# Background weight tiles in a mixer and feed-forward kernel: scaled on ScalarE, clipped one place later on VectorE

## The chip, the cores and the metric

The kernel runs on the 8 cores of one Trainium2 chip. Each core runs the same program on its own share of the tokens, with its own copy of the weights in memory, and no core waits for another. The time is that of the slowest core, in microseconds of the device. The engines of a core are TensorE (PE, matrix products into PSUM banks), VectorE (DVE), ScalarE (ACT), GpSimd (POOL) and SyncE (SP), which here only issues transfers. Each works off its own queue in order and waits for the others by semaphores.

## What is computed

One layer: a gated-slot-attention mixer and a feed-forward part with quantized weights, both from the same normalized input, added to the input. The feed-forward weights are rounded to -1, 0 or +1 times their mean magnitude, and this rounding is what the changed lines do:

```python
def _weight_quant(w):
    scale = 1.0 / jnp.clip(jnp.mean(jnp.abs(w)), 1e-05)
    wq = jnp.clip(jnp.round(w * scale), -1.0, 1.0) / scale
    return w + jax.lax.stop_gradient(wq - w)
...
xn = _layernorm(x, axis=-1)
x = x + _L0_attn_ref(xn, ...) + _L0_ffn_ref(xn, w_gate, w_up, w_down)
```

In `_L0_ffn_ref` the activations are rounded to 8 bits per row, gate and up are products of 1024 by 4096, and down is one of 4096 by 1024. The mixer projects q, k, v and f, runs two recurrences over time with a softmax between them, and ends in a normalization and the product with Wo.

## The kernel before

**Four parts follow each other on a core.** First a forget-gate pass over the 16 row blocks ahead of the core's own (`wf`, `xnTa`, up to about 150 us). Then a state pass, twice 16 blocks (`wk`, `wv`; `kv,wall` products summed in four banks, up to 303 us), at whose ends `STf` is copied out of PSUM, half by ACT and half by DVE. Then the mixer over the core's own 16 blocks of 128 rows, from about 337 us, one turn of the loop at line 1193 for each s (here called a step). Then the feed-forward part from 953 us, which reads the rounded weights from memory.

**Background tiles.** The weights have to be scaled and rounded before the feed-forward part. This is done tile by tile (128 by 1024, f32, 512 KB) beside the first three parts. The list `jobs` holds 200 tiles in this order: 8 of Wo, 32 sums of gate, 32 sums of up, 32 roundings of gate, 32 sums of down, 32 roundings of up, 32 roundings of down. `bg(n)` works off the next n: it writes their instructions into the queues at that place of the program, so places set the order on every engine. The first 76 tiles lie in the first two parts, 124 in steps 0 to 13. Nine places for tiles stand in the second half of each step: one behind the casts `s2_cast`, one behind `ov_el(c, 1)`, one behind `K_(f, 1)`, one behind `Q_(f, 0)`, two behind `Q_(f, 1)`, two behind `V_(f, 0)` and one behind `V_(f, 1)`.

**What a tile costs.** A sum is one instruction, on DVE in the first parts (line 417), on ACT in the mixer (`job_sum`, line 422). A rounding (`job_quant`) is two on DVE: multiply by `wsc` and convert to 8-bit integers `stI` (which rounds), then clip to -1 and 1 into 8-bit floats `stB`. The tile `stB` then goes to `gu_s` or `wd_s` in memory. There are three buffers `stg`, two `stI`, two `stB`. `bg_load` issues the load of a tile on SP as soon as the tile three before has left its buffer; in the queue it stands behind the store of that tile. SP also issues the transposes (`xnTb<-xnb`) and the loads of `xin`.

**A step.** In the order of the code, for block c with f = c + 1 and w = c - 1: `F_(f, 0)`, `AT_(c)` (product, then `b_at` on DVE), `gram(w)`, `F_(f, 1)`, `ok_pe`, `ok_dv` (`b_ok`, `nmax`), `up` 0 to 7 (state update `STf` on DVE), `ok_ex` (exponentials on ACT), `qt_dv`, `Wo_pe` and `Wo_el` (output product, `b_wo` on ACT), `GS_pe`, `GS_el` (gates), `own_stats` (statistics of block s + 2), `BT_` (`b_bt`), `ov_pe`, `ov_el`, `K_(f)`, `Q_(f)`, `KT_(f)` (transposed keys, copied to `b_kt` by DVE), `V_(f)`. The next step's `b_at` on DVE therefore stands behind the last tile of this step.

Of the kernel before, what the change touches and what calls it, by code (L numbers as in the profile page):

```python
# [10 lines left out]
FP8 = mybir.dt.float8e4  # L11
I8 = mybir.dt.int8
# [97 lines left out]
def build_nc():  # L110
# [24 lines left out]
    with es:  # L135
        keys = ["pe", "dv", "sc", "gp"]
        slots = {}
        for n in (["x0", "x1", "t0", "t1", "st0", "st1", "st2", "qs0", "qs1",
# [104 lines left out]
        stg = [at("stg%d" % i, 1024, F32, ST0 + i * 4096) for i in range(3)]  # L243
        stI = [at("stI%d" % i, 1024, I8, ST0 + 12288 + i * 1024) for i in range(2)]
        stB = [at("stB%d" % i, 1024, FP8, ST0 + 14336 + i * 1024) for i in range(2)]

# [125 lines left out]
        stg_tok = [None] * 3  # L372
        stI_tok = [None] * 2
# [24 lines left out]
        loads = []  # L398
        bgn = {"job": 0, "q": 0}

        def bg_load():
            k = len(loads)
            if k == len(jobs):
                return
            kind, m, j = jobs[k]
            src = ap_wo[j * 128:(j + 1) * 128, :] if kind == "wo" else tile_src(m, j)
            loads.append(dma("st%d" % (k % 3), sp, stg[k % 3], src, stg_tok[k % 3]))
# [29 lines left out]
        def job_scale2(m):  # L437
# [5 lines left out]
            t = ts(dv, mean, bk.ap[:, 0:1], 1.0 / (INNER * D), ALU.mult, p,  # L443
                   s2=1e-5, op1=ALU.max)
# [3 lines left out]
        def job_quant(m, j, b, t):  # L448
            q = bgn["q"] % 2
            bgn["q"] += 1  # L450
            tk = ts(dv, stI[q], stg[b], wsc[:, 4 + m:5 + m], ALU.mult, t, wsc_t[m],
                    stI_tok[q])
            stg_tok[b] = tk
            tp = dv(lambda e: e.tensor_scalar(out=stB[q], in0=stI[q], scalar1=1.0,  # L454
                                              scalar2=-1.0, op0=ALU.min, op1=ALU.max,
                                              saturate=False), tk, stB_tok[q])
            stI_tok[q] = tp
# [5 lines left out]
        def bg(n):  # L463

            for _ in range(n):
# [5 lines left out]
                if kind == "wo":  # L471
                    job_wo(j, k % 3, loads[k])
                elif kind == "sum":
                    job_sum(m, j, k % 3, loads[k])
                    if j == 31:
                        job_scale(m)
                    if m == 1 and j == 8:
                        job_scale2(0)
                else:
                    if j == 8 and m < 2:  # L480
                        job_scale2(m + 1)
                    job_quant(m, j, k % 3, loads[k])
                bg_load()
# [53 lines left out]
        for i in range(NP + 1):  # L537
# [44 lines left out]
            if i == 2:  # L582
                bg_load()
                bg_load()
                bg_load()
# [607 lines left out]
        for s in range(NO):  # L1193
# [7 lines left out]
            if w is not None:  # L1201
                gram(w)
            F_(f, 1)
            ok_pe(c, 0)
# [15 lines left out]
            if w is not None:  # L1220
                Wo_pe(w, 1)
                Wo_el(w, 1)
# [194 lines left out]
```

How the kernel before makes its waits and increments, by code:

```python
    def play(self, e):  # L60
        for w, fn, inc in self.ops:
            for k, v in w:
                e.wait_ge(self.sems[k], v)
            if fn is None:
                continue
            i = fn(e)
            if inc is not None:
                i.then_inc(self.sems[inc[0]], inc[1])
```

## Time and profile before

| | us |
|---|---|
| median of three runs (1626.05 to 1629.02) | 1628.3 |
| the profiled execution | 1628.61 |
| its span, slowest core (core 5; cores 1606.8 to 1627.1) | 1627.1 |
| PE busy | 1393.5 (86%) |
| DVE busy | 943.8 (58%) |
| ACT busy | 557.5 (34%) |
| POOL busy | 204.3 (13%) |
| steps 0 to 13 of the mixer | 550.5 |

Times of the trace count from the start of the span. A busy engine isn't always the one that sets the end: the share is a mean over parts with different limits. A bracket such as [2.62 <-DMA gu_s<-stB] behind an instruction says how long its engine stood idle before it, and what ended that. Steps are cut here at the starts of `b_at` on DVE.

### The profile page before, as it was taken

How to read it: one execution, taken by the hardware profiler on the slowest of the kernel's cores; microseconds unless marked ns; L12 is line 12 of the kernel's file. 1: busy time of each engine (PE TensorE's matmuls, PEld its weight loads, DVE VectorE, ACT ScalarE, POOL GpSimd, SP SyncE). 2: the span in 40 equal slices, each digit the busy share in tenths (PEclk: the TensorE clock that was granted, in tenths of full speed). 3: DMA queues.
4: the chain of work that ended last, by engine and by line, in shares of the span. 5: the costliest groups of instructions: out<-in, count | busy, mean ns of one | idle time of the engine just before them, and what ended most of it. 6: DMA issues, size and time to landing. Idle time of an engine off the chain costs nothing.

```text
span 1627.1 us, 24206 instructions; the slowest of 8 cores (1606.8 to 1627.1 us)
## 1 busy us (share of the span) xinstructions
PE 1393.5 (86%) x7996; PEld 711.6 (44%) x7996; DVE 943.8 (58%) x1571; ACT 557.5 (34%) x986; POOL 204.3 (13%) x225
## 2 busy tenths in 40 slices
PE   3776979787778877777778779999999999999997
PEld 1332434454445544444445434444444444444443
DVE  2455455467875567787888535555555555555542
ACT  2555222344457774444445421111111111111111
POOL 1000000011111111111111201111111011111110
PEclk9888999899899999999999989999999999999999
DMA  9997887526665566666653383323323223232322
GB/s 152 221 205 160 244 243 225 166 67 170 179 179 175 180 176 176 166 181 164 188 171 113 116 298 72 72 71 72 72 72 72 72 72 72 64 68 66 69 53 46
DMA packets 193691, 219.70 MB, mean 135 GB/s; under 512 B 125856, under 2 KB 146336, under 8 KB 192416
## 3 DMA queue, kind: packets, MB, share of 16 engines
q1 hardware_dynamic: 187664, 197.18, 45.7%
q0 software_dynamic: 5904, 20.97, 5.8%
q8 instruction: 66, 1.08, 0.3%
q14 instruction: 57, 0.47, 0.1%
HBM read 167.78 MB, written 29.36 MB: 121 GB/s over the span
## 4 chain that ended last, share of the span: by engine, by line
PE 51%; DMA 21%; DVE 16%; issue 6%; ACT 3%; SPq 1%; DVEq 0%; POOL 0%; ACTq 0%; POOLq 0%
PE ps L263 51%; DMA stg<-wgT 5%; DMA stg<-wuT 5%; DVE STf L297 3%; DMA xin<-xp 3%; DMA stg<-wdT 2%; DVE stI L287 2%; DVE part L417 2%; DMA gu_s<-stB 1%; DMA wf<-wfT 1%; DVE stB L454 1%; DVE xnb L289 1%; DVE b_w L297 1%; DMA xin<-xr 1%; PE ps L268 1%
## 5 line engine op out<-in xcount | busy, mean ns | idle before, releaser
L263 PE MATMUL ps<-wgu,xnTb 128*128 128x512 fp8e4 x2048 | 448.0, 380 | 0.6 <-DMA wgu<-gu_s 0.6
L263 PEld LDWEIGHTS ps<-wgu,xnTb 128*128 128x128 bf16 x2048 | 200.8, 98 | 243.3 <-issue 4.1
L280 ACT ACTIVATE sg<-ps,ccol 128x512 f32<-128x512 f32 x128 | 86.1, 684 | 438.6 <-PE ps L263 438.6
L263 PE MATMUL ps<-wd,qT 128*128 128x512 fp8e4 x1024 | 225.1, 381 | 8.4 <-DMA qT<-qb 8.4
L283 DVE TENSOR_TENSOR gu<-ps,sg 128x512 f32<-128x512 f32 x128 | 88.4, 691 | 190.4 <-PE ps L263 179.7
L263 PEld LDWEIGHTS ps<-wd,qT 128*128 128x128 bf16 x1024 | 100.5, 98 | 130.6 <-issue 10.8
L417 DVE TENSOR_REDUCE part<-stg 128x1 f32<-128x1024 f32 x64 | 77.8, 1219 | 66.2 <-DMA stg<-wuT 34.2
L301 POOL CAST b_s<-STf 128x512 bf16<-128x512 f32 x64 | 46.9, 735 | 500.0 <-DVE STf L297 435.8
L263 PE MATMUL ps<-wf,xnTa 128*128 128x512 bf16 x256 | 73.0, 450 | 37.7 <-DMA wf<-wfT 26.0
L1139 DVE TENSOR_REDUCE ccol<-gu 128x1 f32<-128x512 f32 x128 | 87.8, 686 | 14.1 <-DVE gu L283 0.9
L287 DVE TENSOR_SCALAR stI<-stg,wsc 128x1024 int8<-128x1024 f32 x96 | 78.9, 822 | 29.4 <-DMA stg<-wgT 11.9
L297 DVE SCALAR_TENSOR_TENSOR ob<-ps,ccol,xa 128x512 f32<-128x512 f32 x32 | 23.9, 748 | 113.0 <-PE ps L263 113.0
L297 DVE SCALAR_TENSOR_TENSOR STf<-STf,dcol,ps 128x512 f32<-128x512 f32 x120 | 87.4, 738 | 0.6 <-PE ps L263 0.5
L454 DVE TENSOR_SCALAR stB<-stI 128x1024 fp8e4<-128x1024 int8 x96 | 69.9, 728 | 30.7 <-DVE stI L287 14.3
L283 POOL TENSOR_TENSOR xa<-xa,xin 128x1024 f32<-128x1024 f32 x16 | 37.5, 2347 | 395.5 <-DMA xa<-at_s 395.5
L280 ACT ACTIVATE kv<-ps 128x512 bf16<-128x512 f32 x64 | 37.9, 597 | 103.3 <-PE ps L263 103.3
L263 PE MATMUL ps<-b_KV,b_w 128*128 128x512 bf16 x120 | 48.7, 407 | 27.2 <-DVE STf L297 27.2
L263 PE MATMUL ps<-wo,b_oT 128*128 128x512 bf16 x256 | 70.7, 426 | 1.1 <-ACT b_wo L280 1.1
L280 ACT ACTIVATE b_KV<-ps 128x512 bf16<-128x512 f32 x64 | 37.9, 594 | 98.5 <-PE ps L263 98.5
L301 POOL CAST S2b<-STf 128x512 bf16<-128x512 f32 x64 | 59.9, 961 | 82.9 <-DVE STf L301 82.9
L263 PE MATMUL ps<-wk,xnTb 128*128 128x512 bf16 x256 | 66.9, 409 | 0.0
L263 PE MATMUL ps<-xnTb,wq 128*128 128x128 bf16 x1024 | 66.5, 226 | 0.0
(137 smaller groups left out, 1969.2 us busy)
## 6 DMA issues: line engine op xcount, KB each, us to landing
stg<-wgT SPq DMA_DIRECT2D x64, 512.0 KB, 5.7
stg<-wuT SPq DMA_DIRECT2D x64, 512.0 KB, 5.4
stg<-wdT SPq DMA_DIRECT2D x64, 512.0 KB, 4.7
xin<-xr SPq DMA_DIRECT2D x32, 512.0 KB, 4.9
xin<-xp SPq DMA_DIRECT2D x16, 512.0 KB, 6.2
gu_s<-stB SPq DMA_DIRECT2D x64, 128.0 KB, 3.7
at_s<-b_wo SPq DMA_DIRECT2D x32, 256.0 KB, 2.0
wgu<-gu_s POOLq DMA_DIRECT2D x8, 1024.0 KB, 18.7
```

What stands on the lines that cost most here:

```text
L263: return pe(lambda e: e.matmul(out=out, lhsT=lhsT, rhs=rhs, start=start, stop=stop, skip_group_check=True), *toks, mark=mark)
L268: return pe(lambda e: e.transpose(out=out, in_=in_, identity=identb), *toks, mark=mark)
L280: return sc(lambda e: e.activation(out=out, in_=in_, func=func, **kw), *toks)
L283: return lane(lambda e: e.tensor_tensor(out=out, in0=a, in1=b, op=op), *toks)
L287: return lane(lambda e: e.tensor_scalar(out=out, in0=a, scalar1=s1, scalar2=None, op0=op0), *toks)
L289: return lane(lambda e: e.tensor_scalar(out=out, in0=a, scalar1=s1, scalar2=s2, op0=op0, op1=op1), *toks)
L297: return dv(lambda e: e.scalar_tensor_tensor(out=out, in0=a, scalar=s, in1=b, op0=op0, op1=op1, reverse0=rev), *toks)
L301: return lane(lambda e: e.tensor_copy(out=out, in_=in_), *toks)
L417: tk = dv(lambda e: e.tensor_reduce(out=pc, in_=stg[b], axis=AXX, op=ALU.add, apply_absolute_value=True), t)
L454: tp = dv(lambda e: e.tensor_scalar(out=stB[q], in0=stI[q], scalar1=1.0, scalar2=-1.0, op0=ALU.min, op1=ALU.max, saturate=False), tk, stB_ ...
L1139: dv(lambda e: e.tensor_reduce(out=mx, in_=g, axis=AXX, op=ALU.max, apply_absolute_value=True), tg))
```

## The change

A rounding is split in two. `quant_a` scales the tile in place in `stg` on ACT. `quant_b` clips it on DVE from there straight to the 8-bit float `stB`; the scale is 512 times smaller (`wsc` holds 512 times the mean) and the clip is at plus and minus 2^-9, so that the conversion to the 8-bit float does the rounding. The feed-forward part takes its factors from the same `wsc`. The buffers `stI` go, and there are four buffers `stg`.

`bg_a` starts the next tile, `bg_b` clips the oldest one that is scaled. In the mixer each step still has nine of each, but they are spread: `bg_b` behind `gram`, `bg_a` behind `F_(f, 1)` and behind the second `Wo_el`, `bg_b` behind `up(c, 3)` and `up(c, 4)`, `bg_a` behind `K_(f, 0)` and `ov_el(c, 1)`, `bg_b` behind `up(c, 6)`, and then pairs up to the end. In the first two parts `bg(n)` does both at one place. A load is issued for the tile four later, right behind a clip or sum in the code and ahead of that tile's store.

```diff
-        stg = [at("stg%d" % i, 1024, F32, ST0 + i * 4096) for i in range(3)]
-        stI = [at("stI%d" % i, 1024, I8, ST0 + 12288 + i * 1024) for i in range(2)]
-        stB = [at("stB%d" % i, 1024, FP8, ST0 + 14336 + i * 1024) for i in range(2)]
+        stg = [at("stg%d" % i, 1024, F32, ST0 + i * 4096) for i in range(4)]
+        stB = [at("stB%d" % i, 1024, FP8, ST0 + 16384 + i * 1024) for i in range(2)]
...
-            loads.append(dma("st%d" % (k % 3), sp, stg[k % 3], src, stg_tok[k % 3]))
+            loads[k] = dma("st%d" % (k % 4), sp, stg[k % 4], src, stg_tok[k % 4])
...
-            t = ts(dv, mean, bk.ap[:, 0:1], 1.0 / (INNER * D), ALU.mult, p,
-                   s2=1e-5, op1=ALU.max)
+            t = ts(dv, mean, bk.ap[:, 0:1], 512.0 / (INNER * D), ALU.mult, p,
+                   s2=512.0 * F5, op1=ALU.max)
...
-        def job_quant(m, j, b, t):
+        def quant_a(m, j, k, t):
+
+            b = k % 4
+            tk = act(stg[b], stg[b], AF.Copy, t, wsc_t[m], scale=wsc[:, 4 + m:5 + m])
+            clips.append((m, j, k, tk))
+
+        def quant_b(m, j, k, t):
+
+            b = k % 4
             q = bgn["q"] % 2
             bgn["q"] += 1
-            tk = ts(dv, stI[q], stg[b], wsc[:, 4 + m:5 + m], ALU.mult, t, wsc_t[m],
-                    stI_tok[q])
-            stg_tok[b] = tk
-            tp = dv(lambda e: e.tensor_scalar(out=stB[q], in0=stI[q], scalar1=1.0,
-                                              scalar2=-1.0, op0=ALU.min, op1=ALU.max,
-                                              saturate=False), tk, stB_tok[q])
-            stI_tok[q] = tp
+            tp = dv(lambda e: e.tensor_scalar(out=stB[q], in0=stg[b], scalar1=2.0 ** -9,
+                                              scalar2=-2.0 ** -9, op0=ALU.min, op1=ALU.max,
+                                              saturate=False), t, stB_tok[q])
+            stg_tok[b] = tp
+            bg_load(k + 4)
             src = stB[q] if m == 2 else stB[q].rearrange("p (s f) -> p s f", s=2)
             tkn = dma("qs%d" % q, sp, tile_dst(m, j), src, tp)
...
-                    job_quant(m, j, k % 3, loads[k])
-                bg_load()
+                    quant_a(m, j, k, loads[k])
+
+        def bg_b(n=1):
+
+
+            for _ in range(n):
+                if clips:
+                    quant_b(*clips.pop(0))
+
+        def bg(n):
+            for _ in range(n):
+                bg_a()
+                bg_b()
...
             if i == 2:
-                bg_load()
-                bg_load()
-                bg_load()
+                for k in range(4):
+                    bg_load(k)
```

The order of DVE's queue in the end of a mixer step with rounded tiles, before, from the second K^T copy (`b_kt`) to the next step's `b_at` (the mask of the next block's scores):

```order
L301 COPY b_kt_107<-ps 128x1024
L287 TENSOR_SCALAR stI0_118<-stg1_116,wsc_56 128x1024
L454 TENSOR_SCALAR stB0_120<-stI0_118 128x1024
L287 TENSOR_SCALAR stI1_119<-stg2_117,wsc_56 128x1024
L454 TENSOR_SCALAR stB1_121<-stI1_119 128x1024
L287 TENSOR_SCALAR stI0_118<-stg0_115,wsc_56 128x1024
L454 TENSOR_SCALAR stB0_120<-stI0_118 128x1024
L283 TENSOR_TENSOR b_at_106<-ps,utb_44 128x512
```

Three whole tiles, six instructions, stand there. The same place of DVE's queue now, from the first K^T copy on:

```order
L301 COPY b_kt_107<-ps 128x1024
L458 TENSOR_SCALAR stB0_119<-stg0_115 128x1024
L301 COPY S1b_87<-ps 128x1024
L458 TENSOR_SCALAR stB1_120<-stg1_116 128x1024
L301 COPY b_kt_107<-ps 128x1024
L458 TENSOR_SCALAR stB0_119<-stg2_117 128x1024
L458 TENSOR_SCALAR stB1_120<-stg3_118 128x1024
L283 TENSOR_TENSOR b_at_106<-ps,utb_44 128x512
```

Between the second K^T copy and `b_at` stand two instructions where six stood.

ACT's queue in the second half of such a step now (`b_oT` the mixer's output, `b_KV` keys and values, `b_QT` queries); before, the same rows stood there without those of `stg`:

```order
L280 ACTIVATE b_oT0_112<-ps 128x512
L280 ACTIVATE b_KV_109<-ps 128x2x256
L280 ACTIVATE stg2_117<-stg2_117,wsc_56 128x1024
L280 ACTIVATE b_oT0_112<-ps 128x512
L280 ACTIVATE stg3_118<-stg3_118,wsc_56 128x1024
L280 ACTIVATE b_KV_109<-ps 128x2x256
L280 ACTIVATE stg0_115<-stg0_115,wsc_56 128x1024
L280 ACTIVATE b_QT_108<-ps 128x512
```

The scale of a tile now stands in ACT's queue between the mixer's own instructions, and each waits there for the load of its tile.

SP's queue at some stores (`gu_s`) and loads (`stg`), before:

```order
L304 DMA gu_s<-stB0_120 128x2x512
L304 DMA stg2_117<-wuT 128x1024
L304 DMA gu_s<-stB1_121 128x2x512
L304 DMA stg0_115<-wuT 128x1024
L304 DMA gu_s<-stB0_120 128x2x512
```

Each load stands behind the store of the tile three before. The same place of SP's queue now:

```order
L304 DMA stg1_116<-wuT 128x1024
L304 DMA gu_s<-stB1_120 128x2x512
L304 DMA stg2_117<-wuT 128x1024
L304 DMA gu_s<-stB0_119 128x2x512
L304 DMA stg3_118<-wuT 128x1024
```

Each load has moved from behind the store of the tile that frees its buffer to the place ahead of it.

## Rows read from the trace of the kernel before

**Rows 1.** The page's chain that ended last, shares of the span by line:
```profile
PE ps L263 51%; DMA stg<-wgT 5%; DMA stg<-wuT 5%; DVE STf L297 3%; DMA xin<-xp 3%; DMA stg<-wdT 2%; DVE stI L287 2%; DVE part L417 2%; DMA gu_s<-stB 1%; DMA wf<-wfT 1%; DVE stB L454 1%; DVE xnb L289 1%; DVE b_w L297 1%; DMA xin<-xr 1%; PE ps L268 1%
```

**Rows 2.** Busy time by stretch: PE, PEld, DVE, ACT, POOL, PEclk, DMA share, GB/s:
```profile
160.00:230.00 70.00, 70.00 (x317) 31.29 (x316) 33.10 (x29) 20.04 (x34) 4.22 (x8) 0.98 0.90 235
...
230.00:305.00 75.00, 64.84 (x294) 28.68 (x291) 42.41 (x41) 19.15 (x32) 1.20 (x2) 0.95 0.79 238
...
336.70:377.40 40.70, 28.51 (x242) 18.25 (x240) 33.36 (x56) 17.31 (x35) 7.29 (x8) 0.93 0.50 135
...
336.70:887.20 550.50, 427.91 (x3458) 266.66 (x3457) 415.81 (x706) 283.78 (x579) 94.95 (x112) 0.92 0.59 169
...
494.60:529.20 34.60, 29.50 (x251) 18.52 (x249) 19.94 (x37) 27.13 (x55) 5.60 (x8) 0.95 0.54 175
...
647.10:689.40 42.30, 30.52 (x248) 18.93 (x248) 33.21 (x56) 18.04 (x37) 7.29 (x8) 0.94 0.64 170
...
813.10:852.60 39.50, 31.20 (x248) 19.10 (x248) 33.53 (x56) 18.15 (x37) 7.29 (x8) 0.92 0.56 168
...
953.20:1627.10 673.90, 661.91 (x3060) 299.92 (x3060) 334.34 (x599) 121.82 (x165) 75.77 (x48) 0.99 0.32 75
```

**Rows 3.** PE's timeline around the state pass: start, us, instruction, idle before:
```profile
239.09 1.44 PE L263 MATMUL ps<-kv,wall 128*128 128x512 bf16 x3 [8.21 <-DVE STf L301]
...
310.84 2.25 PE L268 MATMUL ps<-identb,b_s 128*128 128x128 bf16 x16 [7.79 <-POOL b_s L301]
```

**Rows 4.** DVE's timeline at the state pass's end, same columns:
```profile
306.51 0.75 DVE L287 TENSOR_SCALAR stI<-stg,wsc 128x1024 int8<-128x1024 f32 x1 [2.10 <-DMA stg<-wgT]
```

**Rows 5.** DVE's timeline in the step from 647.1:
```profile
676.02 0.69 DVE L454 TENSOR_SCALAR stB<-stI 128x1024 fp8e4<-128x1024 int8 x1 [2.62 <-DMA gu_s<-stB]
...
680.89 0.68 DVE L301 COPY b_kt<-ps 128x1024 bf16<-128x1024 bf16 x1
...
686.26 0.75 DVE L287 TENSOR_SCALAR stI<-stg,wsc 128x1024 int8<-128x1024 f32 x1 [2.48 <-DMA stg<-wuT]
...
689.40 0.68 DVE L283 TENSOR_TENSOR b_at<-ps,utb 128x512 bf16<-128x512 f32 x1
```

**Rows 6.** PE's timeline in the steps from 494.6, 647.1 and 887.2:
```profile
505.15 0.58 PE L268 MATMUL ps<-identb,b_qt 128*128 128x128 bf16 x4 [3.22 <-DVE b_qt L297]
...
647.94 0.37 PE L263 MATMUL ps<-b_st,b_at 128*128 128x256 bf16 x1 [5.90 <-DVE b_at L283]
...
653.58 0.39 PE L263 MATMUL ps<-b_sp,SL 128*128 128x512 f32 x1
...
681.72 0.38 PE L263 MATMUL ps<-b_QT,b_kt 128*128 128x128 bf16 x4 [1.71 <-DVE b_kt L301]
...
889.06 0.27 PE L263 MATMUL ps<-b_st,b_at 128*128 128x256 bf16 x1
...
892.77 0.39 PE L263 MATMUL ps<-b_sp,SL 128*128 128x512 f32 x1
```

**Rows 7.** Groups of instructions from 320 to 910 us: busy, mean ns, idle before:
```profile
L287 DVE TENSOR_SCALAR stI<-stg,wsc 128x1024 int8<-128x1024 f32 x92 | 75.9, 825 | 25.9 <-DMA stg<-wuT 10.4 <-DMA stg<-wgT 8.4 <-DMA stg<-wdT 6.8
...
L454 DVE TENSOR_SCALAR stB<-stI 128x1024 fp8e4<-128x1024 int8 x92 | 67.1, 730 | 30.1 <-DVE stI L287 14.0 <-DMA gu_s<-stB 13.1 <-DMA wd_s<-stB 3.0
...
L280 ACT ACTIVATE stg<-stg 128x1024 f32<-128x1024 f32 x32 | 33.7, 1054 | 11.5 <-DMA stg<-wdT 11.2
```

**Rows 8.** The page's costliest groups, the sum on DVE:
```profile
L417 DVE TENSOR_REDUCE part<-stg 128x1 f32<-128x1024 f32 x64 | 77.8, 1219 | 66.2 <-DMA stg<-wuT 34.2
```

**Rows 9.** ACT's timeline in the step from 647.1:
```profile
651.06 0.51 ACT L280 ACTIVATE b_ok<-b_ok,nmax 128x256 f32<-128x256 f32 x1 [1.17 <-DVE nmax L887]
```

**Rows 10.** The chain in order of time, three transfers: start, us, what:
```profile
601.57 3.41 DMA gu_s<-stB
...
668.92 7.00 DMA gu_s<-stB
...
680.04 6.12 DMA stg<-wuT
```

More of the change, by code:

```diff
@@ L11 @@
 FP8 = mybir.dt.float8e4
+F5 = float(np.float32(1e-5))
 I8 = mybir.dt.int8
@@ L137, in build_nc @@
         slots = {}
-        for n in (["x0", "x1", "t0", "t1", "st0", "st1", "st2", "qs0", "qs1",
+        for n in (["x0", "x1", "t0", "t1", "st0", "st1", "st2", "st3", "qs0", "qs1",
                    "a0", "a1", "o0", "o1", "o2", "o3", "y0", "y1", "q0", "q1", "q2", "q3", "wd", "gw"]
@@ L369, in ln_apply @@
             xnb_tok[nb] = d["xnT"]
-        stg_tok = [None] * 3
-        stI_tok = [None] * 2
+        stg_tok = [None] * 4
         stB_tok = [None] * 2
@@ L397, in build_nc, with bg_load @@
             jobs += [(kind, m, j) for j in range(32)]
-        loads = []
+        loads = {}
         bgn = {"job": 0, "q": 0}
-        def bg_load():
-            k = len(loads)
-            if k == len(jobs):
+        def bg_load(k):
+            if k >= len(jobs):
                 return
@@ L461, in job_quant, with bg_a @@
             store_t[m].append(tkn)
-        def bg(n):
+        clips = []
+        def bg_a(n=1):
             for _ in range(n):
@@ L471, in bg @@
                 if kind == "wo":
-                    job_wo(j, k % 3, loads[k])
+                    job_wo(j, k % 4, loads[k])
+                    bg_load(k + 4)
                 elif kind == "sum":
-                    job_sum(m, j, k % 3, loads[k])
+                    job_sum(m, j, k % 4, loads[k])
                     if j == 31:
@@ L478, in bg @@
                         job_scale2(0)
+                    bg_load(k + 4)
                 else:
@@ L1202, in build_nc @@
                 gram(w)
+            bg_b()
             F_(f, 1)
+            bg_a()
             ok_pe(c, 0)
@@ L1222, in build_nc @@
                 Wo_el(w, 1)
+            bg_a()
             if s + 2 < NO:
@@ L1230, in build_nc @@
             up(c, 3)
+            bg_b()
             dc_pe(f)
@@ L1238, in build_nc @@
             s2_cast(1)
-            bg(1)
             up(c, 4)
+            bg_b()
             if s + 2 < NO:
@@ L1245, in build_nc @@
             if s == NO - 2:
[L1246 removed]
+                bg_end = [stg_tok, stB_tok]
                 load_x(0)
@@ L1249, in build_nc @@
             K_(f, 0)
+            bg_a()
             up(c, 5)
@@ L1252, in build_nc @@
             ov_el(c, 1)
-            bg(1)
+            bg_a()
             s1_tr(0, RC)
             up(c, 6)
+            bg_b()
             up(c, 7)
@@ L1259, in build_nc @@
             K_(f, 1)
-            bg(1)
+            bg_a()
+            bg_b()
             Q_(f, 0)
-            bg(1)
+            bg_a()
             KT_(f, 0)
+            bg_b()
             s1_tr(1, RC)
             Q_(f, 1)
-            bg(2)
+            bg_a()
+            bg_b()
             KT_(f, 1)
             V_(f, 0)
-            bg(2)
+            bg_a()
+            bg_b()
             V_(f, 1)
-            bg(1)
+            bg_a()
+            bg_b()
         c = NO - 1
```

1 line of the change is left out of this document (removed).

## The prediction

> **What bounds the kernel now.** I read the chain of waits first, then the busy times stretch by stretch, then the engines' timelines inside one stretch. The chain is half TensorE (PE), but a tenth and more of the span is transfers into the staging tiles `stg`, and further shares are the background work on VectorE (`stI`, `stB`, `part`) [rows 1]. The stretches tell where. The last 674 us (feed-forward part) are PE alone and the change doesn't touch them. The fourteen mixer steps s = 0 to 13 that carry background tiles take 550.5 us, 39.3 a step, while PE is busy 30.5 a step [rows 2]. They are of four kinds. Six full steps that quantize gate or up tiles run from 40.70 (the first) to 42.30 (the one worked below); three quantize down tiles, 39.50 in the row shown; in three the tiles are summed on ScalarE (ACT), 34.60 in the row shown; two are mixed, step 6 and step 13, which has only seven tiles [rows 2]. Between a quant step and a sum step VectorE (DVE) has 33.2 against 19.9 us of work, ACT 18.0 against 27.1, and PE the same. So quant steps are long because of what DVE does, and the reader should look at how the wait reaches PE.
>
> It does so at the end of the step. In the step from 647.1 the last K^T copy on DVE is at 680.89; then come three tiles at two instructions each, one held 2.48 us by its load, and only at 689.40 `b_at`, though its matmuls ended near 682 [rows 5, 6]. PE stands 5.90 us at the start of the worked step for just that, and at 681.72 another 1.71 us for a K^T copy which sat behind a 2.62 us wait for the staging output `stB` to be stored [rows 5, 6]. So the three things that cost are the burst of tiles in the second half, loads that three buffers can't bring sooner, and the second DVE instruction.
>
> The state pass ahead of the mixer (160 to 305 us) has the same illness in a smaller form: PE waits 8.21 us at 230.9 for a state copy that DVE reaches late, and 7.79 us before 310.84, when DVE comes to the copy only behind a tile that itself waited 2.10 us for its load at 306.51 [rows 3, 4]. Transfers are 90% and 79% busy there at 235 and 238 GB/s [rows 2].
>
> **The change part by part.**
>
> *Two DVE instructions become one.* A tile costs DVE 825 + 730 ns now [rows 7]. The clip reads f32 and writes 8-bit floats: no row shows that pair. Nearest are f32 to int8 (825) and int8 to fp8 (730); the far bound is a pass that reduces 1024 f32 at one rate, 1219 [rows 7, 8]. I take 0.78. Nine tiles: 9 x 1.55 = 14.0 falls to 9 x 0.78 = 7.0 us a step, so DVE has about 33.2 - 7 = 26.
>
> *The scale goes to ACT.* The nearest row is the in-place absolute sum of the same tile there, 1054 ns [rows 7]; I take 1.1 with 1.05 and 1.25 as ends. Nine make 9.9 us: ACT rises from 18.0 to 28 us of a step, just as in the sum steps (27.1) [rows 2]. Most lies in gaps. The one in front of the row exponentials fits into a gap of 1.17 us in front of `b_ok` [rows 9] and delays them by 0 to 0.2.
>
> *Spreading.* Three of nine clips leave the second half: one goes right behind the gram product, into DVE's wait for PE, one behind `up(c, 3)` and one behind `up(c, 4)`. After the last K^T copy two clips are left instead of three whole tiles, so `b_at` starts at about 680.9 + 0.6 + 1.6 = 683.1, while PE still runs F until 684: the 5.90 goes entirely, and the 1.71 with it. What is late next is PE itself. The wait also costs a slow restart: from the first `b_at` product to the second SL product it took 653.58 - 647.94 = 5.64 us, and without a wait ahead 892.77 - 889.06 = 3.71 [rows 6]: 1.93 more. Sum 9.54. Against it: the clip behind `up(c, 3)` stands in DVE's busiest stretch, in front of the second `b_bt`: 0.75; the ACT gap 0.1; and the stores.
>
> *Stores.* The store of a tile is now queued behind the load of the tile four later, not before the one three later. Landings were 3.41 us in the good case and 7.00 in the bad [rows 10]. There are still two `stB`, so a clip waits for the store two clips back. In the second half clips are some 2.4 us apart, two apart 4.8: a landing of 3.4 costs nothing, one of 7.0 costs 2.9 for each pair, which DVE can only catch up in the first half. I take 1.0 us a gate or up step, ends 0 and 3. Net gain 9.54 - 1.85 = 7.7 a step.
>
> *Four buffers.* A load is issued at the clip of the tile four before; in my reading of the order the tightest pairs are then 6.5 to 8 us apart, against a landing of 6.12 us for a load in the worked step [rows 10]. So ACT waits seldom and shortly for a load. The first fill has one load more; in the forget-gate pass, where the chain goes through transfers, that is 0 to 1, I take 0.5.
>
> *Sum over the steps.* Six gate or up steps 6 x 7.7 = 46.2. Three down steps: no store wait to win, a shorter wait of PE, 6.5 each = 19.5. Three sum steps: the scan of loads on ACT moves; PE waited 3.22 us at 505.15 for `b_qt` because ACT ran late after loads [rows 6]; I take 2.5 each = 7.5. Two mixed steps 4 each = 8. Together 81.2: 550.5 becomes 469, 33.5 a step.
>
> *State pass.* A fourth transfer in flight can fill the transfer engines from 0.90 to about 0.98 in the first half and from 0.79 further in the second [rows 2]: 32 tiles take about 79 us now (70 of PE's work and the wait), 2.46 each; at 2.2 each they win 8; I take 6 of the 8.21. In the second half DVE keeps up, and of 7.79 about 3 stay for the copy, the casts and the transposes: 3.5 won, not all of 4.8. Together 9.5, ends 3 and 13.
>
> Total 81.2 + 9.5 - 0.5 = 90.2. The profiled execution took 1628.6 (span 1627.1 and 1.5 around it), the median of three is 1628.3: 1628.6 - 90.2 = 1538.4.
>
> *A rule that speaks against it.* By the rows a tile has 1.1 + 0.78 = 1.88 us of engine time after and 1.55 before [rows 7]; if engine time as such decided, 92 tiles x 0.33 would make the kernel 30 us longer, 1659. By the waits above it is 90 shorter, and I go by the waits, since the sum steps are 27.1 us of ACT and yet the shortest of the steps [rows 2]. The Trainium skill (ScalarE: Activation LUTs, Rules for kernel authors) says that multiplications belong on VectorE, not ScalarE; its formula (What ACT_TABLE_LOAD costs) gives an estimate of 1.13 us for 1024 columns with one scale operand; the row, without such an operand, has 1.05. By that rule the time would be the 1659.
>
> **The rivals.**
>
> *The waits only move (20%).* The loads are now awaited on ACT, whose queue holds silu and exponentials of the mixer, and the stores by the clips. For it: in the sum step the tiles already sit on ACT and it still takes 34.6; a gate or up step of 42.30 us has its transfers 64% busy [rows 2], at 33.5 it would be 81%, and landings grow. Against it: that was with three buffers and a burst. Steps of 36.5: 14 x 36.5 = 511, 39.5 won, and 7 in the state pass: 1582.
>
> *PE alone is left (12%).* Its work is 29.5 us in a sum step [rows 2], and a part of that is slow restart. With steps of 31.5: 441, 109 won and 13 ahead: 1507.
>
> *Slower: ACT's queue becomes the path (4%).* Every scale stands in order ahead of something that PE waits for. If each of nine waited for its load on ACT as the one on DVE did (2.48), and nothing hid it, a step would be 33.5 + 22 = 55. It decides from 6.4 us a step (39.9 - 33.5), that is 0.7 us per scale. At 1.5 us per scale: 14 x 47 = 658, 107 lost, 9 won ahead: 1726. The plainer form, that a tile's engine time decides, gives the 1659 above and shares this 4%. Against both: with more lead and 5 us of room on ACT, most scales find their tile landed.
>
> *The clip is slow.* At 1219 ns a clip costs 0.44 more; three of nine are on the path: 1.3 us in each of ten quant steps, 1551. That is inside the forecast's band. That gain and new waits cancel within the 0.2% that a measurement can tell (3 us) has 2%.
>
> **How the numbers follow.** Forecast 1538, band 1515 to 1565, 62%; moved waits 1565 to 1600, 20%; PE alone 1490 to 1515, 12%; slower 4%; same 2%. The range of 8 in 10 takes the band and the near half of both neighbours: 1508 to 1578. Faster 94%, same 2%, slower 4%.
>
> **What would show it.** Steps between `b_at` starts near 33.5, gate steps no more than 1 to 1.5 above down steps; PE's wait for `b_at` (5.90 in the worked step) nearly gone; clips of 0.75 to 0.83 and scales of 1.05 to 1.15 us; the 8.21 below 3. Wrong would make it: waits of `stg` on ACT for `stg` loads above 1 us in most places, or of `stB` on DVE for stores above 20 us in all; PE's `b_at` wait kept by a late clip; or a shorter gap that doesn't shorten the step because another engine is found late behind it.

## The result: 1580 us, half of the gain that was forecast

| | us | against before, 95% interval |
|---|---|---|
| before, the runs beside it, median of four | 1628.6 | |
| changed kernel | 1579.4 and 1581.2 | 0.9707 [0.9685, 0.9728] |
| forecast | 1538 (1508 to 1578) | 0.945 |

In some executions the cores of one die showed a lower granted clock and took longer (here two of four, 1719 and 1725 us), and every time, median and ratio in this document is taken from the others. The change gains 48 us in place of 90, and the time, 1580 us, lies 2 us above the range.

The gain by place, from the starts of `b_at` on DVE in the profiled execution (span 1579.6 against 1627.1):

| | before | forecast | after |
|---|---|---|---|
| first `b_at` (end of the state pass) | 336.7 | 327.7 | 328.95 |
| six gate or up steps, mean | 41.5 | 33.8 | 39.1 |
| three down steps, mean | 40.5 | 34.0 | 38.0 |
| three sum steps, mean | 35.2 | 32.7 | 31.9 |
| two mixed steps, mean | 37.4 | 33.4 | 34.2 |
| steps 0 to 13 | 550.5 | 469 | 512.8 |

So 7.7 us come from ahead of the mixer, 37.7 from its fourteen steps, and some 2 from the rest. The steps with tiles to quantize are where the forecast fails: a gate or up step gained 2.4 us and not 7.7, a down step 2.5 and not 6.5. The busy times answer to [rows 2] (stretch, its length, then PE, PEld, DVE, ACT, POOL, PEclk, DMA share, GB/s):

```profile
328.95:841.80 512.85, 418.78 (x3458) 264.54 (x3457) 336.41 (x614) 377.95 (x671) 82.43 (x112) 0.93 0.63 180
654.50:694.90 40.40, 31.54 (x248) 19.21 (x248) 25.32 (x47) 27.15 (x47) 5.92 (x8) 0.90 0.69 179
478.60:510.00 31.40, 27.89 (x251) 18.14 (x249) 20.01 (x37) 26.98 (x56) 5.59 (x8) 1.00 0.59 189
155.00:230.00 75.00, 70.46 (x319) 31.33 (x318) 40.29 (x37) 23.25 (x40) 4.22 (x8) 0.98 0.98 251
```

The second line is the up step worked below, the third a sum step. The work moved as forecast: DVE from 33.2 to 25.3 us of an up step, ACT from 18.0 to 27.2. Yet that step lasts 40.4 with no engine busier than 31.5, and the sum step, with the same work on ACT and 5 us less on DVE, 31.4. Something other than work sets the up step. The waits of the fourteen steps name it (us in total, times, longest):

```profile
DVE stB L458 <- DMA gu_s<-stB: 70.3, 32, 4.8
PE ps L263 <- DVE b_at L283: 37.5, 10, 4.4
DVE stB L458 <- DMA wd_s<-stB: 31.9, 18, 4.2
ACT stg L280 <- DMA stg<-wuT: 17.0, 8, 3.7
ACT stg L280 <- DMA stg<-wgT: 14.5, 9, 3.5
ACT stg L280 <- DMA stg<-wdT: 10.2, 7, 2.4
```

The clips wait 102 us for stores (16 before, [rows 7]), and PE still waits 37.5 us for `b_at`. In the chain that ended last, within the mixer, the transfers of stores are together the largest part, larger than PE's own:

```profile
by line: PE ps L263 22.0%; DMA gu_s<-stB 20.3%; issue 13.0%; DMA wd_s<-stB 8.6%; DVE STf L297 6.2%; DVE stB L458 4.0%; DVE b_w L297 2.9%; DVE b_qt L297 2.6%; SPq L304 2.2%; PE ps L268 1.9%; DVE b_ok L283 1.9%; ACT b_ok L280 1.5%; DVE lnst L
```

Stores are 28.9% of the 513 us (20.3 and 8.6). On DVE, the second half of the step from 654.5 answers to [rows 5]:

```profile
679.77 0.69 DVE L458 TENSOR_SCALAR stB<-stg 128x1024 fp8e4<-128x1024 f32 x1 [2.36 <-ACT b_QT L280]
680.38 0.68 DVE L301 COPY b_kt<-ps 128x1024 bf16<-128x1024 bf16 x1
685.76 0.70 DVE L458 TENSOR_SCALAR stB<-stg 128x1024 fp8e4<-128x1024 f32 x1 [4.70 <-DMA gu_s<-stB]
687.31 0.69 DVE L458 TENSOR_SCALAR stB<-stg 128x1024 fp8e4<-128x1024 f32 x1 [0.25 <-DMA gu_s<-stB]
687.92 0.68 DVE L301 COPY b_kt<-ps 128x1024 bf16<-128x1024 bf16 x1
692.68 0.69 DVE L458 TENSOR_SCALAR stB<-stg 128x1024 fp8e4<-128x1024 f32 x1 [4.08 <-DMA gu_s<-stB]
694.30 0.69 DVE L458 TENSOR_SCALAR stB<-stg 128x1024 fp8e4<-128x1024 f32 x1 [0.93 <-DMA gu_s<-stB]
694.91 0.68 DVE L283 TENSOR_TENSOR b_at<-ps,utb 128x512 bf16<-128x512 f32 x1
```

and the chain there (start, us, what) shows the loop that the clips run in:

```profile
681.02 6.12 DMA gu_s<-stB
...
687.31 0.70 DVE stB L458
688.55 5.59 DMA gu_s<-stB
...
694.30 0.06 DVE stB L458
```

A clip, the issue of its store, its landing, and then the clip two later, which needs the same `stB`: from 679.77 to 687.31 and on to 694.30, 7.5 and 7.0 us for each two clips. The last K^T copy starts 33.4 us into the step, hardly sooner than before (33.8), and behind it two more clips go through the loop ahead of `b_at`, which starts at 694.91. PE stands for it:

```profile
695.75 0.37 PE L263 MATMUL ps<-b_st,b_at 128*128 128x256 bf16 x1 [4.44 <-DVE b_at L283]
```

SP's queue shows what stands ahead of such a store (start, us, issue):

```profile
680.60 0.33 SPq L304 DMA_DIRECT2D stg<-wuT  x1
681.02 0.38 SPq L304 DMA_DIRECT2D gu_s<-stB  x1
```

The store of 128 KB is issued 0.4 us behind a load of 512 KB. Over the whole execution the median landing of a gate or up store went from 3.7 us before to 5.1 (`gu_s`); the first experiment tells whether the order is the reason.

In the state pass the middle wait is nearly gone, and the one at its end isn't, as answers to [rows 3]:

```profile
231.99 0.97 PE L263 MATMUL ps<-kv,wall 128*128 128x512 bf16 x3 [0.55 <-DVE STf L301]
301.72 2.26 PE L268 MATMUL ps<-identb,b_s 128*128 128x128 bf16 x16 [7.19 <-POOL b_s L301]
```

At that end DVE's clips come late twice, first behind a scale on ACT and then behind a store, and the copy `STf` stands behind the last of them:

```profile
290.19 0.69 DVE L458 TENSOR_SCALAR stB<-stg 128x1024 fp8e4<-128x1024 f32 x1 [6.96 <-ACT stg L280]
...
298.32 0.69 DVE L458 TENSOR_SCALAR stB<-stg 128x1024 fp8e4<-128x1024 f32 x1 [1.21 <-DMA gu_s<-stB]
298.93 1.28 DVE L301 COPY STf<-ps 128x512 f32<-128x512 f32 x2
```

### The profile page after: what moved, and what is told of

Its sections match the earlier page's. It is cut to its first block, busy times and chain, and to the rows that moved or that the text cites. A ratio compares the mean times of both kernels' runs of the same rounds, so it can differ in the third digit from the quotient of the medians.

```text
span 1579.6 us, 24175 instructions; the slowest of 8 cores (1563.3 to 1579.6 us)
## 1 busy us (share of the span) xinstructions
PE 1379.6 (87%) x7996; PEld 707.2 (45%) x7996; DVE 861.4 (55%) x1475; ACT 655.6 (42%) x1082; POOL 191.3 (12%) x225
## 4 chain that ended last, share of the span: by engine, by line
PE 57%; DMA 19%; DVE 12%; issue 7%; ACT 3%; SPq 2%; DVEq 0%; POOL 0%; ACTq 0%; POOLq 0%
PE ps L263 56%; DMA gu_s<-stB 7%; DMA wd_s<-stB 3%; DMA xin<-xp 3%; DMA stg<-wgT 3%; DVE STf L297 2%; DMA stg<-wuT 1%; DVE stB L458 1%; DMA wf<-wfT 1%; DVE b_w L297 1%; PE ps L268 1%; DMA xin<-xr 1%; SPq L308 1%; DVE b_qt L297 1%; SPq L304 1%
## 5 line engine op out<-in xcount | busy, mean ns | idle before, releaser
L458 DVE TENSOR_SCALAR stB<-stg 128x1024 fp8e4<-128x1024 f32 x96 | 67.1, 699 | 136.6 <-DMA gu_s<-stB 71.5
L280 ACT ACTIVATE stg<-stg,wsc 128x1024 f32<-128x1024 f32 x96 | 109.6, 1143 | 41.3 <-DMA stg<-wuT 17.0
L263 PE MATMUL ps<-wf,xnTa 128*128 128x512 bf16 x256 | 69.9, 436 | 36.4 <-DMA wf<-wfT 25.5
L301 POOL CAST b_s<-STf 128x512 bf16<-128x512 f32 x64 | 42.7, 670 | 476.3 <-DVE STf L297 440.8
L283 POOL TENSOR_TENSOR xa<-xa,xin 128x1024 f32<-128x1024 f32 x16 | 37.5, 2345 | 395.1 <-DMA xa<-at_s 395.1
L280 ACT ACTIVATE qb<-q 128x1024 bf16<-128x1024 int8 x32 | 33.8, 1057 | 81.2 <-DVE q L287 81.2
L263 PE MATMUL ps<-wk,xnTa 128*128 128x512 bf16 x256 | 63.4, 393 | 0.0
L263 PE MATMUL ps<-xnTb,wq 128*128 128x128 bf16 x1024 | 63.2, 220 | 0.0
L301 POOL CAST qb<-q 128x1024 bf16<-128x1024 int8 x32 | 38.2, 1194 | 204.2 <-DVE q L287 204.2
```

The costliest lines, as they stand in the source:

```text
L263: return pe(lambda e: e.matmul(out=out, lhsT=lhsT, rhs=rhs, start=start, stop=stop, skip_group_check=True), *toks, mark=mark)
L280: return sc(lambda e: e.activation(out=out, in_=in_, func=func, **kw), *toks)
L283: return lane(lambda e: e.tensor_tensor(out=out, in0=a, in1=b, op=op), *toks)
L301: return lane(lambda e: e.tensor_copy(out=out, in_=in_), *toks)
L458: tp = dv(lambda e: e.tensor_scalar(out=stB[q], in0=stg[b], scalar1=2.0 ** -9, scalar2=-2.0 ** -9, op0=ALU.min, op1=ALU.max, saturate=Fals ...
```

## Experiments

All ratios are to the kernel before, run beside them, with the 95% interval. "Waits for stores" are those of the clips in the trace, in the mixer unless said otherwise. The step means are gate or up, then down steps.

### The store ahead of the load

```diff
-            bg_load(k + 4)
             tkn = dma("qs%d" % q, sp, tile_dst(m, j), src, tp)
+            bg_load(k + 4)
```

> The changed kernel with one edit: in `quant_b` the store of a tile is issued ahead of the load of the tile four later, as in the kernel before. Theory A (a clip waits for the store two clips back, and that store lands late because it is queued behind a load): landings of `gu_s<-stB` fall from a median of 5.1 us to about 4, the store is issued 0.42 us earlier, so two clips per 6.9 us become two per 5.5; with three such rounds in the second half of a step a gate or up step falls from 39.1 to about 35.5, a down step from 38.0 to about 35, the time from 1580 to about 1550. Theory B (ACT's wait for loads holds everything): loads are issued 0.4 us later, steps grow by 0 to 1 us, 1580 to 1590. Theory C (the transfer engines are full, order doesn't matter): 1575 to 1585, the stores' wait on DVE stays near 100 us in all.

Measured: 1551.1 (1549.8 to 1555.7), ratio 0.9543 [0.9511, 0.9576]. Steps 36.2 and 34.8. Waits for stores fell from 102 to 59 us, PE's for `b_at` from 37.5 to 12.5. The median landing of a gate or up store fell from 5.1 to 3.5 us, by the order of two issues alone. So more than half of what the stores cost comes from their place behind a load: 29 of the 41 us that the third run wins.

### Stores from another queue

```diff
-            tkn = dma("qs%d" % q, sp, tile_dst(m, j), src, tp)
+            tkn = dma("qs%d" % q, gp, tile_dst(m, j), src, tp)
```

> The changed kernel with one edit: the stores of tiles are issued by POOL on its own queue, not by SP behind the loads. Theory A with the queue as the cause of late landings: landings fall to 3 or 4 us, gate steps to about 35, the time to about 1550. Theory A with shared transfer engines as the cause: landings stay near 5, the time stays at 1570 to 1585. Theory B: no change, 1575 to 1585. A cost of its own may show: POOL's casts of the state stand behind stores that wait for a clip.

Measured: 1595.9 (1592.5 to 1611.8), ratio 0.9824 [0.9772, 0.9875], some 16 us longer than the changed kernel and above every theory's range. Steps 39.7 and 39.0. Waits for stores 105 us, landings 4.9 and 4.4 us: a queue of their own, POOL's, brought the stores in hardly sooner, and some issues now stand behind casts on POOL. What makes a landing from POOL as long, the loads in flight or the issue from POOL itself, the run doesn't tell; it only shows that the move doesn't help. The Trainium skill (DMA: Bandwidth & Descriptors, Issuing engines are not separate DMA queues) says that transfers run on the same 16 engines and interleave there, whoever issues them; 4.9 against 5.1 us agrees.

### Four output tiles

```diff
+        stB += [at("stX%d" % i, 1024, FP8, LN0 + 8192 + i * 1024) for i in range(2)]
...
-            q = bgn["q"] % 2
+            q = bgn["q"] % 2 if o is None else o
```

The two more tiles share the memory of `xnb0`; the nine `bg_b` of a step take 2, 0, 1, 0, 1, 2, 3, 0, 1 (`o`), so that the shared ones are used only where `xnb0` is free. The state pass keeps two.

> The changed kernel with four output tiles in the mixer instead of two (the other two lie in the normalized row block `xnb0`, in the part of a step in which it is free); order of loads and stores as in the changed kernel. Theory A: the clips' wait for stores vanishes whatever a landing takes; the stores' share of DVE's idle time falls from 102 us (70 gate and up, 32 down) below 20, gate and up steps from 39.1 to about 34.5, down steps from 38.0 to about 34, the time from 1580 to about 1540. Theory B: loads still come late on ACT, steps of 38 or more, 1570 or more. Theory C: loads and stores only stretch, 1570 or more.

Measured: 1539.3 (1537.5 to 1541.2), ratio 0.9457 [0.9437, 0.9477]. Steps 33.7 and 33.8, the fourteen steps 469.8. Waits for stores are 16 us, and of PE's wait for `b_at` 0.4 us is left. The chain in the mixer is PE's, and the gate and up stores hold 2.1% of it in place of 20.3:

```profile
by line: PE ps L264 48.3%; issue 12.2%; DVE STf L298 4.9%; PE ps L269 4.7%; DVE b_qt L298 2.7%; DVE b_ok L284 2.1%; DMA gu_s<-stB 2.1%; DVE b_w L298 2.0%; ACT b_ok L281 1.8%; DMA stg<-wuT 1.7%; DMA stg<-wdT 1.5%; DMA stg<-wgT 1.4%; DMA wd_s
```

Two of its steps, by busy times:

```profile
329.05:798.87 469.82, 400.25 (x3458) 258.76 (x3457) 336.50 (x614) 374.38 (x671) 82.91 (x112) 0.97 0.66 197
593.70:627.70 34.00, 27.84 (x249) 18.11 (x247) 25.42 (x47) 26.93 (x47) 5.92 (x8) 1.00 0.76 218
```

The landing of a store did not get shorter (5.5 us); nobody waits for it. PE's clock in the fourteen steps is 0.97 against 0.93, and PE is busy 400 us in place of 419 with the same 3458 matmuls: of the 43 us that the steps are shorter, 18.5 are the same work done in less busy time, as the clock's rise alone would give (419 x 0.93 / 0.97 = 402), and 24.5 are idle time.

### Three staging tiles, six output tiles

```diff
-        stg = [at("stg%d" % i, 1024, F32, ST0 + i * 4096) for i in range(4)]
+        stg = [at("stg%d" % i, 1024, F32, ST0 + i * 4096) for i in range(3)]
```

with six `stB` behind them, in the state pass too; a load is issued for the tile three later.

> The changed kernel with the same memory cut another way: three staging buffers and six output tiles instead of four and two (a load is issued for the tile three later). Theory A: no clip waits for a store any more, but a load has some 5 us of lead in the second half against landings of 5 to 6, so ACT waits about 1 us at four places: gate and up steps of about 36.5, the time about 1558. Theory B (loads hold everything): loads with less lead make it slower than the changed kernel, 1590 to 1610.

Measured: 1577.7 (1575.6 to 1583.8), ratio 0.9701 [0.9669, 0.9733]. Steps 36.2 and 36.6, first `b_at` at 337.6. No wait for a store is left at all; the loads took their place, first on ACT and from there on the clips:

```profile
DVE stB L458 <- ACT stg L280: 68.0, 42, 4.8
ACT stg L280 <- DMA stg<-wdT: 33.0, 18, 5.3
ACT stg L280 <- DMA stg<-wuT: 21.6, 12, 3.9
ACT stg L280 <- DMA stg<-wgT: 19.1, 13, 4.3
```

The steps are those of theory A, but the time lies 20 us above its 1558, in part since the wait in the middle of the state pass is back (10.40 us), which it left out. Against the run with four and four this is 38 us, 8.6 of them ahead of the mixer. The fourth staging tile is worth about as much as the two outputs.

### Four output tiles everywhere, store first

The edits of the first and the third run together, and `% 4` in the state pass.

> Four output tiles everywhere (also in the state pass) and the store of a tile issued ahead of the load that follows it. Theory (waits for stores were all that the forecast missed): with four tiles in the mixer alone the time was 1539 and 16.8 us of the clips' waits for gate and up stores were left, most of them in the state pass, whose end kept its wait of about 7 us. With four there too that wait should fall below 4 and the first b_at start at about 325 in place of 329; steps stay at 33.7: 1533 to 1537. Rival (the loads are next late): the store ahead of each load on SP's queue delays loads that nothing covers, waits of stg on ACT go from about 28 us in the mixer to over 45, steps to 34.5 or more: 1540 to 1550.

Measured: 1538.6 (1536.3 to 1545.2), ratio 0.9442 [0.9408, 0.9476]. The first `b_at` is at 326.3, PE's wait at the state pass's end 4.41 us in place of 6.45 in the third run, and 0.2 us of waits for stores is left. But the steps are 34.2 and 34.0, and the time can't be told from the third run's: the theory's 1533 to 1537 wasn't reached, and neither do the loads' waits reach the rival's 45 (30 us). Once stores cover themselves, landing sooner gains next to nothing.

### The places undone

```diff
+        def place(n):
+            for _ in range(n):
+                more = bgn["job"] < len(jobs)
+                bg_a()
+                if len(clips) > 1 or not more or jobs[bgn["job"] - 1][0] != "quant":
+                    bg_b()
```

called where the kernel before has its `bg(1)` and `bg(2)`.

> The changed kernel with the spreading undone: the nine places are those of the kernel before (all in the second half of a step), each clip still one place behind its scale, four staging tiles and two output tiles. Theory (two clips for each store landing, about 6.9 us a pair, are what sets the step): nine tiles packed into the second half need about 31 us there, so the quant steps grow from 39.1 to 43 to 46 and the time to 1615 to 1645, a gain against before of nothing to 13. Rival (the stores limit the rate wherever the places are, and a step is long enough for nine of them): places matter little, steps 38 to 40: 1575 to 1590.

Measured: 1626.6, ratio 0.9986 [0.9965, 1.0007]: no gain is left. Steps 43.6 and 41.9, waits for stores 121 us, waits of ACT for loads 69. The theory holds. With two output tiles and the load ahead of the store, the scale on ACT, the single DVE instruction and the fourth staging tile win nothing in the mixer (556.2 us for the fourteen steps against 550.5) as long as the tiles come in a burst.

### Four output tiles, the scale on VectorE again

```diff
-            tk = act(stg[b], stg[b], AF.Copy, t, wsc_t[m], scale=wsc[:, 4 + m:5 + m])
+            tk = ts(dv, stg[b], stg[b], wsc[:, 4 + m:5 + m], ALU.mult, t, wsc_t[m])
```

> Four output tiles in the mixer as in the run at 1539, but the scale goes back to VectorE, in place, at the same places. Theory (the move to ACT is worth what it takes off VectorE, once stores don't bind): nine scales of 0.7 to 0.85 us put 6.3 to 7.6 us back on VectorE, whose work is then about 33 of a 33.7 us step; quant steps 37 to 39, time 1565 to 1590. Rival one (the gain came from buffers and places alone): 1536 to 1545. Rival two (a scale is better on VectorE, ACT's queue is the costly one): below 1536.

Measured: 1539.6 (1539.2 to 1540.1), ratio 0.9442 [0.9416, 0.9468]. My theory falls and the first rival stands: the move to ACT is worth nothing here. DVE has two instructions for a tile, nearly as long as before (1.48 us in place of 1.55), by line over 160 to 840 us (busy, mean ns, idle before; the 30 clips into the added tiles are a group of their own), 0.78 and 0.70 us each:

```profile
L288 DVE TENSOR_SCALAR stg<-stg,wsc 128x1024 f32<-128x1024 f32 x96 | 74.9, 780 | 21.1 <-DMA stg<-wgT 9.3 <-DMA stg<-wuT 7.4 <-DMA stg<-wdT 4.3
...
L459 DVE TENSOR_SCALAR stB<-stg 128x1024 fp8e4<-128x1024 f32 x66 | 46.1, 699 | 5.4 <-DMA gu_s<-stB 4.6 <-DVE stg L288 0.3
```

Gate or up steps are 1.3 us longer than in the third run (35.1 against 33.7), down steps 0.3, and the first `b_at` is 4.1 sooner, with PE's wait at the state pass's end at 2.90 us in place of 6.45; the eleventh run looks into that. With four output tiles the gain is not in the engine time taken off VectorE.

### Old places, four output tiles

The edits of the sixth and the third run together, with the nine places taking the output tiles 0, 1, 2, 3, 0, 1, 2, 3, 1.

> Both at once: the places of the kernel before (second half of a step) and four output tiles in the mixer, with the scale on ACT and four staging tiles. It prices the spreading without the waits for stores. Theory (the forecast's working of the burst): the last K^T copy has two tiles more behind it, and the loads, issued at the clips, come in a burst too, so ACT waits for loads: quant steps 36 to 38 against 33.7, time 1555 to 1580. Rival (with enough output tiles the places don't matter): 1537 to 1545. Rival (places matter as much as in the kernel before): steps of 40 and more, 1600 or above.

Measured: 1577.4 (1571.6 to 1577.8), ratio 0.9662 [0.9626, 0.9699], inside the theory's 1555 to 1580. Steps 38.0 and 37.5; ACT waits 49 us for loads and PE 34 us for `b_at`. So with four output tiles the places are worth 38 us (1577.4 against 1539.3), with two 46 (1626.6 against 1580). The 38 is not the burst alone: the clips still wait 22 us for stores here, and 20 us for the row block `xnb0`, in whose memory two of the tiles lie (1.5 us in the third run).

### The changed kernel, the scale on VectorE again

The edit of the seventh run with two output tiles.

> The changed kernel (two output tiles, four staging tiles, tiles spread out) with the scale on VectorE in place, so that only the move to ScalarE is undone. With four output tiles undoing it changed nothing (1540 against 1539). Theory (the clip's wait for the store sets the step, whichever engine scales): the wait stays, and VectorE, which now also scales, has less room to catch up: 1578 to 1600, steps of gate and up tiles 38.5 to 41. Rival (with the scale on VectorE a tile's clip is held up later, so its store has more time, and ScalarE's loads no longer wait): 1550 to 1572, steps of 36 to 38.

Measured: 1588.1 (1585.0 to 1589.1), ratio 0.9744 [0.9695, 0.9794], an interval that overlaps the changed kernel's. Steps 39.8 and 38.4, the waits for stores still 74 us in the state pass and the mixer. Whichever engine scales, the step stays about where the stores hold it. At the state pass's end the scale does matter: with nothing else changed, PE's wait there is 2.91 us in place of 7.19:

```profile
300.17 0.38 PE L268 MATMUL ps<-identb,b_s 128*128 128x128 bf16 x4 [2.91 <-POOL b_s L301]
```

### The places alone, in the kernel before

Nine `bg(1)` where the changed kernel has its nine `bg_b()`, nothing else changed:

```diff
             if w is not None:
                 gram(w)
+            bg(1)
             F_(f, 1)
...
             V_(f, 0)
-            bg(2)
+            bg(1)
```

> The kernel before (two VectorE instructions, int8 between them, three staging tiles, two output tiles, its own order of store and load) with nothing changed but the places: nine single tiles spread over the step where the changed kernel has its clips. Theory (the spreading is the part that pays, and buffers limit it): three staging tiles let a load start only when the tile three back is done, so some waits stay, but the burst of three tiles ahead of the last copy is gone: quant steps 37 to 39 against 41.5, 1590 to 1610. Rival (spreading pays only together with the fourth staging tile): within 0.5% of before, 1620 to 1636. Rival (it is all of the gain): 1575 to 1585, as the changed kernel.

Measured: 1589.0 (1586.0 to 1592.9), ratio 0.9748 [0.9699, 0.9798], 1 us below the theory's near end. Steps 38.6 and 37.5, nearly the changed kernel's, with two DVE instructions, three staging and two output tiles. There a clip issues its store before the next load, and the waits are small:

```profile
PE ps L263 <- DVE b_at L283: 8.6, 7, 1.8
DVE stI L287 <- DMA stg<-wgT: 6.5, 4, 3.3
DVE stB L454 <- DMA gu_s<-stB: 5.7, 7, 2.0
```

So 39 of the 48 us are had by moving nine lines.

### The scale on VectorE in the state pass alone

```diff
+            if bg_on[0] == "sc":
                 tk = act(stg[b], stg[b], AF.Copy, t, wsc_t[m], scale=wsc[:, 4 + m:5 + m])
+            else:
+                tk = ts(dv, stg[b], stg[b], wsc[:, 4 + m:5 + m], ALU.mult, t, wsc_t[m])
```

in the kernel of the fifth run.

> Four output tiles everywhere, store ahead of load, and the scale on VectorE in the state pass (where its first b_at came at 324.9 with the scale on VectorE against 329 on ScalarE) and on ScalarE in the mixer. Theory (the end of the state pass waits for ScalarE's scale there, 10.8 to 12.2 us being the longest wait of a clip for it): the first b_at at 322 to 325, steps as in the run before, 1531 to 1537. Rival (that was the stores, already gone): no change, 1536 to 1541.

Measured: 1541.2 (1534.6 to 1543.2), ratio 0.9454 [0.9409, 0.9499], the first `b_at` at 326.9. PE's wait at the state pass's end did fall, from 4.41 to 2.90, but the first `b_at` came no sooner and the time is the same: the theory falls. The mixer's part is the fifth run's, and its fourteen steps took 474.5 us here against 469.1 there, so differences of 5 us between single traces show nothing.

### Near to the places alone, with four staging tiles

The edits of the first and the seventh run on the changed kernel, with two output tiles: scale and clip on DVE, the store first, four staging tiles.

> The kernel before with its places spread has steps of 38.6 with hardly a wait for a transfer in it. This run comes near to that kernel with a fourth staging tile: places spread, scale and clip both on VectorE, two output tiles, the store ahead of the next load, and four staging tiles. Theory (the third staging tile is what holds the kernel with the places alone: a load can start only late, and waits hide in the order of VectorE): steps of 35 to 37 as with ScalarE's scale and the store first (36.2), 1550 to 1562. Rival (two VectorE instructions for a tile and two output tiles make the step, staging doesn't): steps 38 to 39.5, 1578 to 1592.

Measured: 1559.8 (1551.8 to 1560.8), ratio 0.9581 [0.9525, 0.9636]. Steps 36.6 and 36.4, the first `b_at` at 329.1. The time is the theory's: against the places alone 11 us come ahead of the mixer (340.1 there) and 18 in its fourteen steps (492.3 against 510.6), though DVE still has two instructions for a tile. Beside the staging tiles this run differs in its first instruction, which writes f32 in 780 ns in place of int8 in 825; that is 0.4 us a step. It also scales one place or more ahead of the clip, and its staging tile comes free at the clip and not at the first instruction, so the fourth staging tile's share of the 29 us is not shown by itself.

Against the first run this one differs in the engine of the scale alone, as the ninth does against the changed kernel: 1551.1 with the scale on ACT against 1559.8, and 1580 against 1588.1. The intervals overlap both times. So with two output tiles the move to ACT may be worth 8 or 9 us, which is not shown; with four it is worth nothing.

**Which kernel is best.** The third, fifth, seventh and eleventh run (four staging and four output tiles, tiles spread out) can't be told apart at 1538.6 to 1541.2; each beats both kernels, the changed one by some 40 us.

## Why the prediction was wrong, step by step

**The step that failed is "Stores".** It priced them at 1.0 us a gate or up step with ends 0 and 3, 6 us in all, and named no price for them in the down steps. With two more output tiles, which take the clips' waits for stores from 102 to 16 us, these steps took 33.7 and 33.8, so the stores cost 5.4 us in each of six and 4.2 in each of three; the fourteen steps differ by 43.0 (512.8 against 469.8). That is 37 more than the 6 that were priced, of the 81.2 - 37.7 = 43.5 that the mixer's sum was too high. The mechanism was named (two `stB`, a clip waits for the store two back, a landing of 7.0 costs 2.9 for each pair). Two things in its size were wrong. The landings of [rows 10] were taken as the spread of good and bad cases, though in the kernel before a store stood ahead of the next load; the change puts it behind one, which the text said and didn't price, and the order alone makes 5.1 out of 3.5 (first run). And 1.0 us is a third of what one late pair was said to cost, where three late pairs follow each other: a late store makes the next clip late, that its store, and so on through the burst that still ends a step, 7.0 to 7.5 us for each two clips, with the K^T copy and `b_at` queued behind them on DVE.

**The rest of the mixer's sum was nearly right, if anything some 6 us too favourable.** 33.8, 34.0, 32.7 and 33.4 were forecast for the four kinds of steps; in the third run they are 33.7, 33.8, 32.1 and 34.8, the fourteen 469.8 against 469, and the time 1539.3 against 1538. But the forecast's 469 holds 6 us for stores, and without them its own sum is 463: that the two numbers meet so closely is in part luck, and two traces of the same mixer differ by 5 us (fifth and eleventh run). That PE would be next late held there: its wait for `b_at` fell to 0.4 us.

**Single prices held or came out lower.** A clip takes 699 ns (0.78 forecast, and below the 0.75 to 0.83 that were listed), a scale on ACT 1143 (1.1):

```profile
L280 ACT ACTIVATE stg<-stg,wsc 128x1024 f32<-128x1024 f32 x96 | 109.6, 1143 | 41.3 <-DMA stg<-wuT 17.0 <-DMA stg<-wgT 14.5 <-DMA stg<-wdT 9.9
...
L458 DVE TENSOR_SCALAR stB<-stg 128x1024 fp8e4<-128x1024 f32 x96 | 67.1, 699 | 136.6 <-DMA gu_s<-stB 71.5 <-DMA wd_s<-stB 31.9 <-ACT stg L280 16.0
```

The estimate of 1.13 us from the formula of the Trainium skill (ScalarE: Activation LUTs, What ACT_TABLE_LOAD costs) agrees with the 1143 ns. Its rule that a multiplication belongs on VectorE is half borne out: on VectorE the same scale takes 780 ns, and yet the kernel is neither faster nor slower for it (1539.6 against 1539.3).

**What the gain was put down to was partly wrong.** The text names three causes: the burst, loads that three buffers bring too late, and the second DVE instruction. The runs bear out the first two, at 38 to 46 us and 38 us. The third costs nothing that can be measured once the tiles are spread and have four outputs. The sum for a step could come out nearly right all the same, since it was made from the end of the step and goes by what is left behind the last copy there; that this is why is argued and not shown.

**State pass.** 9.5 less 0.5 was forecast, 7.7 came. The middle gave 7.7 of its 8.21 (6 taken), transfers being 98% busy there as forecast. The end gave 0.6 where 3.5 was taken. What failed is "DVE keeps up": its clips wait there for scales in ACT's queue (6.96 us in the lines above), and the next clip then waits for the late one's store. Either cure shortens PE's wait of 7.19 us: to 5.16 with the store first, to 4.41 with four output tiles besides, and to 2.90 or 2.91 in all four runs with the scale on VectorE, three of which have two output tiles there. So the move to ACT lengthens this wait. How much of the time it costs isn't shown, since PE comes to the wait later in those four runs (at 295.4 to 299.9 us against 294.5) and the first `b_at` came at 324.9 to 329.1 in them against 328.95.

**The rivals.** What happened is nearest to the first of them, "the waits only move", at 20%: steps of 36.5 and 1582 there, 36.6 and 1580 measured, with the stores' share of that mechanism much larger than the loads' (102 against 42 us). Its 36.5 was set and not worked out from rows, so that its number came true so closely is luck in part. The range was to take the near half of that rival only; nothing in the profile spoke for the near half, and the half of 1565 to 1600 ends at 1582 and not at the 1578 that was written down. Of the signs listed for a wrong forecast, "waits of `stB` on DVE for stores above 20 us in all" came true five times over. PE alone, ACT's queue as the path and a slow clip did not come about.

What stays open: how far the last 1 or 2 us between the steps of the best versions come from the places of the two shared output tiles, which wait for `xnb0` (8 us in the fifth run), and whether a queue that holds nothing else would bring the stores in sooner, since POOL's didn't.

## What to carry to other kernels

When a change makes a stage faster, price its buffers again at the new pace: a tile that is written out needs as many output buffers as clips come up in one issue, landing and wait, here four were enough for a loop of 7 us and clips some 2 to 3 us apart (three were not tried). In a queue that holds big loads and small stores, issue the store first: here its landing became 1.6 us shorter, and the loads' 0.2 to 0.3 longer (medians of gate and up loads 5.9 and 6.0 us in the first run, 5.7 and 5.7 in the changed kernel). And try the places alone before moving work between engines: nine moved lines gave 39 us, the move from one engine to the other none with four output tiles, and with two perhaps 8 or 9, which is not shown.

## What the chip showed that I had not expected

A 128 KB store lands in 3.5 us issued ahead of a 512 KB load on the same queue and in 5.1 behind it; issued from POOL's queue it took 4.9, for a reason that no run here tells. A clip from f32 straight to an 8-bit float takes 699 ns for 128x1024, less than either of the two instructions it replaced (825 and 730), and an f32 scale in place on VectorE 780. ACT's scale with a scale operand takes 1143 ns against 1051 for the sum without one. And PE's granted clock over the fourteen steps rose from 0.93 to 0.97 when its waits for `b_at` went, from 0.90 in the step shown of the changed kernel to 1.00 in the one of the third run.
